# The projection piece of a head moved behind the transposes and the values

### Which function is being tuned?

```python
h = concatenate([tokens(x), txt], axis=1)            # (4, 577, 128)
n = layernorm(h)
q, k, v = n @ Wq, n @ Wk, n @ Wv                     # 8 heads, 64 wide for q and k, 128 for v
scores = einsum('bqhk,bshk->hbqs', q, k) / sqrt(64)
scores = where(scores == 0, -1e9, scores)
o = einsum('hbqs,bshd->bqhd', softmax(scores), v)
y = o.reshape(b, s, 8 * 128) @ Wo + bo + n
h = h + layernorm(y) * gamma + beta
m = layernorm(h)
p = softmax(m @ Ws + bs); e = argmax(p)              # one expert of 8 for a token
h = h + max(p) * (gelu(m @ W1[e] + b1[e]) @ W2[e] + b2[e])
```

### Which lines change?

The call that issues a head's projection piece stands behind the transposes (`turn`) and the values, and no longer between the scores and the transposes. All other programs, waits and buffers are as they were.

```diff
             for i in range(LAST):
                 if i + 3 < LAST:
                     scores(i + 3)
-                if i in FILL_AT:
-                    fill(*FILL_AT[i])
                 turn(i)
                 if i >= 1:
                     values(i - 1)
+                if i in FILL_AT:
+                    fill(*FILL_AT[i])
             values(LAST - 1)
```

### What did one profiled run look like?

One profiled execution on the slowest core, in us unless ns is written; L12 is line 12 of the kernel. 1 busy time (PEld: TensorE's weight loads), 2 busy tenths in 40 slices (PEclk: granted clock), 3 DMA queues, 4 the chain that ended last, 5 costly groups with the idle time before them and its releaser, 6 DMA issues. The chain is left out here.

```text
span 627.8 us, 13177 instructions
## 1 busy us (share of the span) xinstructions
PE 554.1 (88%) x4058; PEld 504.5 (80%) x4059; DVE 436.1 (69%) x1258; ACT 360.6 (57%) x852; POOL 172.1 (27%) x396
## 2 busy tenths in 40 slices
PE   4896799999999999999999999999999996187883
PEld 3894388898889898888989889889999895087773
DVE  2423587877878887887797797778878784354662
ACT  3104367676676676675667667666666663154551
POOL 3101000023133223223323313313332334522333
PEclk9558899999999999999999999999999999587998
DMA  9809699210111011011011011011001100030000
GB/s 260 175 12 289 149 275 275 60 34 6 35 39 23 18 39 25 14 39 35 6 39 39 2 37 39 3 39 39 18 24 37 39 6 6 23 94 26 18 22 10
DMA packets 38299, 37.18 MB, mean 59 GB/s; under 512 B 2966, under 2 KB 32384, under 8 KB 38109
## 3 DMA queue, kind: packets, MB, share of 16 engines
q1 hardware_dynamic: 33820, 32.07, 20.8%
q0 software_dynamic: 1728, 3.02, 1.6%
q10 hardware_dynamic: 2688, 1.32, 0.9%
HBM read 12.90 MB, written 13.60 MB: 42 GB/s over the span
## 5 line engine op out<-in xcount | busy, mean ns | idle before, releaser
L1159 PE MATMUL O<-V,stage 128*128 128x128 f32 (+1 forms) x1600 | 205.3, 275 | 4.0 <-DVE y_row L830 2.9
L1159 PEld LDWEIGHTS O<-V,stage 128*128 128x128 f32 (+1 forms) x1600 | 191.2, 192 | 5.4 <-issue 4.1
L457 ACT ACTIVATE stage<-PT 128x640 f32<-128x640 f32 x160 | 112.3, 702 | 79.8 <-PE PT L1145 78.9
L449 ACT ACTIVATE prob<-stage,rmax 128x577 f32<-128x577 f32 x160 | 124.3, 777 | 8.2 <-DVE rmax L812 6.3
L805 DVE TENSOR_SCALAR stage<-SL 128x577 f32<-128x577 f32 x160 | 119.8, 749 | 4.3 <-PE SL L1134 4.0
L812 DVE CUSTOM_DVE_ANT_0 stage<-SL,stage 128x577 f32<-128x577 f32 x160 | 120.7, 754 | 1.1
L1145 PE MATMUL PT<-ident,prob 128*128 128x128 f32 (+1 forms) x800 | 115.0, 274 | 0.3 <-ACT stage L457 0.3
L830 DVE SCALAR_TENSOR_TENSOR y_row<-O,rden,y_row 128x128 f32<-128x128 f32 x160 | 56.1, 351 | 81.7 <-PE O L1159 76.7
L1134 PE MATMUL SL<-KHL,QS 128*128 128x290 f32 x320 | 104.9, 342 | 4.6 <-issue 4.2
L1145 PEld LDWEIGHTS PT<-ident,prob 128*128 128x128 f32 (+1 forms) x800 | 93.8, 142 | 12.0 <-issue 8.8
L1134 PE MATMUL SL<-KHL,QX 128*128 128x290 f32 x320 | 90.8, 298 | 0.0
(11 more groups left out here) (162 smaller groups left out, 689.0 us busy)
## 6 DMA issues: line engine op xcount, KB each, us to landing
QX<-QS SPq DMA_DIRECT2D x40, 256.0 KB, 3.8
rows_by_expert<-blank SPq DMA_DIRECT2D x8, 1254.0 KB, 13.6
stage<-in_x_dram SPq DMA_DIRECT2D x12, 196.0 KB
stage<-in_L_ffn_W_dram SPq DMA_DIRECT2D x1, 2048.0 KB, 8.8
stage<-in_L_tok_W_dram SPq DMA_DIRECT2D x1, 1176.0 KB, 5.5
V<-rows_by_expert SPq DMA_DIRECT2D x17, 66.0 KB, 1.8
h_row<-in_txt_dram ACTq DMA_DIRECT2D x4, 256.0 KB, 13.3
V<-in_L_attn_Wv_dram SPq DMA_DIRECT2D x1, 512.0 KB, 6.6
```

Of the source, the lines that this page charges most:

```text
L449: nc.scalar.activation(prob[:, g % 2, :], score[:, g % 2, :], ACT.Exp, bias=rmax[:, g % 2:g % 2 + 1], scale=-1.0, accum_out=den[:, g % 4:g ...
L457: nc.scalar.activation(pT[:, g % 2, :], PTf[:, 0:NT * P], ACT.Copy).then_inc(pt_evac, 1)
L1159: last = nc.tensor.matmul(O[:, 0:D], pT[0:n, g % 2, t * P:(t + 1) * P], Vt[b % 2][0:n, t, h * D:(h + 1) * D], start=(t == 0), stop=(t == NX))
```

### How fast was the old version?

| what | value |
|---|---|
| time, median of 3 | 626.26 us (625.22 to 626.41) |
| the profiled execution: its time, its span | 629.72 us, 627.8 us |
| TensorE matmul busy | 554.1 us, 88% |
| TensorE weight load busy | 504.5 us, 80% |
| VectorE busy | 436.1 us, 69% |
| ScalarE busy | 360.6 us, 57% |
| GpSimd busy | 172.1 us, 27% |
| mean granted clock of TensorE | 0.939 |

### Faster or slower?

Change in run time: -3.1%.

The changed kernel takes 606.61 us (606.13 to 607.82) against 626.09 us: a ratio of 0.9694, 95% interval 0.9676 to 0.9712. It is faster by 19.5 us, about twice the 10 us forecast.

The account below looks back on a forecast made before the run. The prediction took TensorE to set the head loop's pace. About 14 us won at waits for bank Q, less 4 us lost through ScalarE, gave net about 10 us: 616.5 us, 611 to 625 in 8 of 10 cases.

Parts of the forecast that it names:

- That TensorE sets the pace in the loop: Head loop: TensorE bounds the time and waits only for short stretches, the largest in front of the projection pieces.
- That the waits in front of the pieces are the ones to be won: Before key chunks (6.7 us) and value halves (1.8 + 1.8): later pieces find bank Q free, about 14 us won.
- the values now end one piece earlier: VectorE's query subtraction follows add_head, which waits for the values; so it is delayed less than the pieces; no size given.
- the three terms that were in the sum: Waits for bank Q: 12 chunks at 0.7 us, 3 halves behind queries at 0.7, 11 halves at about 0.3.
- every piece was to start 1.2 us plus its own length later against its head: Head loop: each piece, put behind its head's transposes and values, starts about 1.2 us plus its own length later.
- That ScalarE loses 0.1 to 0.3 us behind each queries piece, 4 us together: Transposes two heads after queries come just as PT is free: 0.1 to 0.3 us lost in each of 19 tiles.
- The way to slower: ScalarE without slack: 73 pieces each delay a later transpose 0.35 us, 25 us against 14, near 637 us; slower 0.08.

### Why the prediction had the direction right and half the size

**The main cause.** VectorE runs its program in order. But for a short reciprocal, each of its turns begins with add_head (line 830), which adds a head's values to the output and so needs TensorE's product with the values. With the queries piece ahead of the values, VectorE stood idle for the piece's 0.9 us, in the very turn in which it has 1.41 us more to do, the subtraction for the low parts of the queries. One turn of the loop belongs to one head, 8 to a tile; a queries piece stands in head 0, key chunks in heads 2 and 4, value halves in heads 6 and 7. Before, in a turn whose queries piece started at 219.03 us:

```profile
220.47 1.28 PE L1159 MATMUL O<-V,stage 128*128 128x128 f32 x10
...
221.79 0.35 DVE L830 SCALAR_TENSOR_TENSOR y_row<-O,rden,y_row 128x128 f32<-128x128 f32 x1 [1.28 <-PE O L1159]
...
222.84 0.76 DVE L812 CUSTOM_DVE_ANT_0 stage<-SL,stage 128x577 f32<-128x577 f32 x1
```

The subtraction came out late, and TensorE then waited for it, at whatever it needed of VectorE next: at the bank Q, into which all pieces go, or at the bank O of the values. With the queries piece alone moved behind the values, the kernel took 612.0 us: 14.3 of the 19.5 us. With all other pieces moved and the queries left, it took 625.0 us, 1.3 us less than before. With every piece behind the transposes but still ahead of the values it took 617.0 us, and the turns that stall behind a queries piece, those of head 2, gained next to nothing (3.54 us in place of 3.60). VectorE's idle time ahead of add_head fell from 76.7 to 57.7 us, and the loop by 18.9 us; as VectorE's work is unchanged, its idle time had to fall with the loop, and the row says only where. That VectorE goes by its program's order shows in the trace: before, the copies that the subtraction needs had ended at 222.47 us, and it started at 223.63, behind the maximum, which ended at 223.60. The Trainium skill says on its page "PSUM — Partial Sum Buffer" (Engine vs sequencer instructions) that VectorE's queue is strictly first in, first out; this trace agrees.

**That TensorE sets the pace in the loop.** Right, but only as an average: most of its short stalls came from VectorE, which had no spare time in the turns behind a queries piece.

**That the waits in front of the pieces are the ones to be won.** This is the step that failed. The forecast took the listed waits for bank Q as the whole of what could be won, each removed because its waiter comes later: 12 key chunks at 0.7 us, 3 value halves at 0.7, 11 halves at 0.3, 14 us in all. More could be won: in the changed kernel with one exponential on ScalarE moved ahead as well, which takes the forecast loss at the transposes away, the loop was 22.2 us shorter. The waits behind a queries piece are places at which one delay of VectorE shows, and the place of the waiter does not remove them: with only the waiters moved, they vanished at bank Q and as many stalls stood before the values (8.2 us in 12 new waits for add_head, 1.8 us in 2 for ScalarE); with only the queries pieces moved, they vanished though the waiters stood where they had stood. The forecast had also said that the values now end one piece earlier, which is the cause, but put no price on it. For the chunks of head 4 and the halves of head 6 the step held, as far as is shown: with every piece between the transposes and the values, where add_head still comes behind the piece, the turns of heads 4 to 7 and of the next heads 0 and 1 were 7.2 us shorter together.

**The sum, term by term.** Turn lengths give 6.0 us from heads 2 and 3 of the first four tiles of three images, net of the new loss at the transposes, and 8.5 us without that loss (with the exponential moved ahead), where 8.4 was forecast. Heads 6 and 7 with the next heads 0 and 1 gave 3.6 us, where 3.3 was forecast, and the fifth tiles of these images 1.2 us net, 1.9 without the loss, where 2.1 was forecast. So the three terms that were in the sum came out as priced. For the chunks of head 2 and the halves of the fifth tiles that is luck in part: the delay was read rightly from the trace, 0.77 us, but it went for another reason than the one given. Two amounts were not in the sum:

- The last image, which has queries pieces but nothing that waits for Q behind them: 3.6 us (four head-2 turns from 3.66 to 2.75). Its sign was in the list of waits of before, three of the 5 waits from add_head to the values, and was passed over.
- Heads 4 and 5: 4.6 us (12 x (5.29 - 4.90)). Before, the chunk of head 4 started 0.76 us after the scores where an unhindered piece starts at 0.62, which shows as no wait of a matmul in 10 of the 12 turns. That is 0.14 us of 0.39; the rest is not taken apart. The gain hangs on the place of the chunks, for it came in full with the queries pieces left where they were, and not at all with the queries pieces alone moved. Whether an earlier start of VectorE or the later waiter gave it is shown in part only: 2.6 of the 4.6 us came with the chunks still ahead of the values.

A smaller slip changed nothing in the sum: every piece was to start 1.2 us plus its own length later against its head, and the queries piece starts 1.67 us later (2.29 us after the scores in place of 0.62).

**That ScalarE loses 0.1 to 0.3 us behind each queries piece, 4 us together.** Right. The transposes of head 2 came about 0.25 us late (0.87 us after the scores in place of 0.62) behind each of the 19 pieces, 4.8 us in all. With one exponential moved into ScalarE's gap ahead of the copies, that delay went and the kernel took 604.1 us; the loop was 3.3 us shorter, not 4.8, since in the last image the next scores waited instead. After its copy out of PT, the buffer of the transposes, ScalarE stood longer for the end of a piece than the 0.4 to 0.6 us forecast (1.31 us ahead of a copy of the queries), and that cost no more.

**The way to slower,** that ScalarE has no slack and each of the 73 pieces delays a later transpose by 0.35 us, did not occur: ScalarE's new idle time ahead of its copies (21.8 us for queries, 20.4 for chunks, 37.1 for halves) stands in place of idle time elsewhere, above all ahead of the copies out of PT, which fell from 78.9 to 21.8 us.

In a sum, the gain before losses was forecast at 14 us and was 22.2, the loss was forecast at 4 and was 3.3, both by the kernel with the exponential moved ahead. The range, 611 to 625, was too high because the list of waits for one bank was taken for the whole of what the order costs.

### What carries over to other kernels?

When an engine's listed waits are short and scattered, look for a common releaser before adding them up: if one late engine ends several of them, moving a waiter can move the wait to the next thing needed from that engine, as it did here behind the queries pieces. Price a reordering by when the late engine may start. Here it paid to place work that feeds nothing soon behind the work that the late neighbour waits for, most of all in the turns where that neighbour has extra to do. A stretch of the same loop without the suspected waiter (here the last image, which stalled as well) tests such a cause before anything is changed.

### What did the runs show of the hardware that was not expected?

A wait listed before a matmul is shorter than the delay: where 0.61 us was listed ahead of the chunk of head 2 (11 times), it started 0.77 us later than an unhindered piece, 1.39 us after the scores in place of 0.62; where 0.16 us was listed ahead of the half of head 6, it started 0.33 us later. Matmuls follow one another before the earlier one's modelled end (starts 0.13 us apart at 0.30 us each), so some 0.16 us of a delay is hidden by that overlap; a shorter delay, such as the 0.14 us at head 4, shows no matmul wait at all.

TensorE's busy time is no measure of work: for the same 4058 matmuls it fell from 554.1 to 546.0 us, while half of the score matmuls (those on the tile QS), with nothing changed in them, rose from 104.9 to 117.1 us (mean 342 to 380 ns). Before, and after:

```profile
L1134 PE MATMUL SL<-KHL,QS 128*128 128x290 f32 x320 | 104.9, 342 | 4.6 <-issue 4.2
...
L1134 PE MATMUL SL<-KHL,QS 128*128 128x290 f32 x320 | 117.1, 380 | 4.4 <-issue 4.3
```

The rise comes with the chunks and halves that now stand ahead of scores: with these moved and the queries left it was 117.2 us, with the queries alone moved 105.2.

The Trainium skill's page "Perfetto Trace Analysis" (Identifying the Most-Contended Engine) says that the busy share of the matmuls is not a good measure of how close a kernel is to its roofline, and names two others instead, one of them the busy share of the weight loads. Here the time of the weight loads moved less, from 504.5 to 501.9 us, which fits.
